# One residual block pair on Trainium2: a bank of its own for each tile of the first pair, another split of the first loads, and a new order of the units

**Profiler page.** The page is one execution under the profiler, slowest core; times in us unless marked ns, Lnnn a source line. Parts: engine busy times, 40 slices in busy tenths (PEclk is TensorE's granted clock), DMA queues, the critical chain, the costliest instruction groups (busy, mean ns, idle before and its releaser), DMA issues.

```text
span 210.0 us, 3252 instructions
## 1 busy us (share of the span) xinstructions
PE 205.1 (98%) x1197; PEld 179.4 (85%) x1197; DVE 133.2 (63%) x206; ACT 115.8 (55%) x191; POOL 0.2 (0%) x4
## 2 busy tenths in 40 slices
PE   7998999999999999999999999999999999999994
PEld 2777888888888999988889899998988999988894
DVE  1757896789780786876545886759585656324802
ACT  4578880698570937329627663426494743158700
POOL 0000000000000000000000000000000000000000
PEclk9999999999999999999999999999999999999999
DMA  5988867610000045005550042030021100000202
GB/s 176 269 325 235 311 208 181 217 64 0 0 0 3 0 149 161 0 0 165 143 189 0 2 124 72 0 94 0 5 100 50 55 0 0 0 3 0 101 0 100
DMA packets 8754, 18.37 MB, mean 88 GB/s; under 512 B 2274, under 2 KB 2786, under 8 KB 8610
## 3 DMA queue, kind: packets, MB, share of 16 engines
q1 hardware_dynamic: 8448, 17.64, 27.0%
q10 hardware_dynamic: 290, 0.52, 0.8%
HBM read 16.07 MB, written 2.10 MB: 87 GB/s over the span
## 4 chain that ended last, share of the span: by engine, by line
PE 90%; DMA 3%; DVE 2%; SPq 2%; ACT 1%; issue 1%
PE ps_c L331 7%; PE ps_c L332 7%; PE ps_c L333 7%; PE ps_d L332 7%; PE ps_d L331 7%; PE ps_d L333 7%; PE ps_b L332 6%; PE ps_b L331 6%; PE ps_b L333 6%; PE ps_a L354 6%; PE ps_a L358 6%; PE ps_a L364 6%; PE ps_a L378 3%; DMA b_raw<-b_dram 3%; PE ps_w L439 3%; PE ps_w L331 1%
## 5 line engine op out<-in xcount | busy, mean ns | idle before, releaser
L332 PE MATMUL ps_b<-h_lo,w_hi 128*128 128x256 f32 (+1 forms) x104 | 30.3, 292 | 0.0
L331 PE MATMUL ps_b<-h_hi,w_hi 128*128 128x256 f32 (+1 forms) x104 | 30.3, 292 | 0.0
L333 PE MATMUL ps_b<-h_hi,w_lo 128*128 128x256 f32 (+1 forms) x104 | 30.3, 291 | 0.0
L1121 DVE SCALAR_TENSOR_TENSOR w_sum<-ps_w,wo_raw 128x512 f32<-128x512 f32 x24 | 16.5, 686 | 19.3 <-PE ps_w L439 19.2
L819 ACT ACTIVATE h_hi<-ps_a 128x512 fp32r<-128x512 f32 x28 | 15.6, 590 | 23.2 <-PE ps_a L378 23.2
L828 ACT ACTIVATE g_full<-ps_c,bias_sb 128x512 f32<-128x512 f32 x32 | 21.9, 684 | 11.0 <-PE ps_c L333 10.1
L1138 DVE TENSOR_TENSOR g_lo<-g_full,g_hi 128x512 fp32r<-128x512 f32 x28 | 19.1, 688 | 12.4 <-ACT g_hi L838 12.2
L1132 DVE SCALAR_TENSOR_TENSOR h_lo<-ps_a,h_hi 128x512 fp32r<-128x512 f32 x28 | 18.6, 684 | 12.0 <-ACT h_hi L819 12.0
L332 PE MATMUL ps_d<-g_lo,fc_hi 128*128 128x256 f32 (+1 forms) x80 | 25.7, 321 | 0.0
L331 PE MATMUL ps_d<-g_hi,fc_hi 128*128 128x256 f32 (+1 forms) x80 | 25.7, 321 | 0.0
L333 PE MATMUL ps_d<-g_hi,fc_lo 128*128 128x256 f32 (+1 forms) x80 | 25.6, 320 | 0.0
(11 more groups left out here) (132 smaller groups left out, 378.5 us busy)
## 6 DMA issues: line engine op xcount, KB each, us to landing
b_raw<-b_dram SPq DMA_DIRECT2D x7, 512.0 KB, 3.6
f_raw<-f_dram SPq DMA_DIRECT2D x6, 480.0 KB, 4.6
expert_raw<-experts_in_dram SPq DMA_DIRECT2D x8, 256.5 KB, 2.9
x_raw<-x_dram SPq DMA_DIRECT2D x8, 256.0 KB, 4.1
out_dram<-x SPq DMA_DIRECT2D x7, 256.0 KB, 2.1
wo_raw<-wo_dram SPq DMA_DIRECT2D x4, 256.0 KB, 6.7
raw<-fc_dram SPq DMA_DIRECT2D x1, 1024.0 KB, 8.6
raw<-fc_dram SPq DMA_DIRECT2D x1, 768.0 KB, 6.0
```

The lines of the kernel that those rows point to most:

```text
L331: pe.matmul(acc, w[0], v[0], start=start, stop=False, skip_group_check=True)
L332: pe.matmul(acc, w[0], v[1], start=False, stop=False, skip_group_check=True)
L333: return pe.matmul(acc, w[1], v[0], start=False, stop=stop, skip_group_check=True)
L1121: dve.scalar_tensor_tensor(out=w_sum[:, n % 2, :], in0=ps_w[:, :], scalar=ALPHA, in1=wo_raw[:, j, :], op0=ALU.mult, op1=ALU.add).then_inc( ...
```

**Old kernel.**

| | us |
|---|---|
| median of 3 runs (lowest to highest) | 212.05 (211.94 to 212.28) |
| the profiled execution's own time | 211.72 |
| its span | 210.0 |
| TensorE busy in the span, 1197 products | 205.1 (98%) |
| VectorE busy | 133.2 (63%) |
| ScalarE busy | 115.8 (55%) |

**Reference program.**

```python
def layer0(x, expert_ids, wi, wo, ...):          # per batch row: x [256, 256], 8 rows
    hidden_i = jnp.einsum('bsd,fd->bsf', x, wi)   # wi [1024, 256]
    hidden_i += ALPHA * jnp.einsum('bsr,fr->bsf', jnp.einsum('bsd,rd->bsr', x, common_wi_a), common_wi_b)
    hidden_i += _expert_lora(x, expert_ids, experts_wi_a, experts_wi_b)      # rank 16, by row
    hidden_i = jax.nn.relu(hidden_i)
    hidden_o = jnp.einsum('bsf,df->bsd', hidden_i, wo)
    hidden_o += ALPHA * jnp.einsum('bsr,dr->bsd', jnp.einsum('bsf,rf->bsr', hidden_i, common_wo_a), common_wo_b)
    hidden_o += _expert_lora(hidden_i, expert_ids, experts_wo_a, experts_wo_b)
    return hidden_o

def layer1(x, indices, fc1_w, fc1_b, fc2_w, fc2_b, experts_w, experts_b):
    h = jax.nn.gelu(jnp.einsum('bnd,hd->bnh', x, fc1_w) + fc1_b, approximate=False)
    shared = jnp.einsum('bnh,sh->bns', h, fc2_w) + fc2_b                     # 192 columns
    expert_x = jnp.einsum('bnh,bph->bnp', h, experts_w[indices]) + experts_b[indices][:, None, :]   # 64 columns
    return jnp.concatenate([shared, expert_x], axis=-1)

x = x + layer0(x, itok_B_0_7, ...)
return x + layer1(x, itok_B_0_15, ...)
```

**Modification.**

- In the first pair each of the eight tiles of the hidden layer has a PSUM bank: tile 0 ps_w, 1 ps_b, 2 and 3 ps_c, 4 and 5 ps_d, 6 and 7 ps_a. The low-rank intermediate of every pair is in ps_a[1], which tile 7 waits for.
- ScalarE requests the first eighth of wi, ahead of the indices; SP requests the other one and the other quarters, the last of them behind the b1 factors.
- `a_first(c)` makes the products of tiles 0 and 1 by operand: both hi by hi, then both lo weights, then both lo x. In the kernel before, each tile had its three products in turn.
- The lists of all engines have a new order from then on; the work in them is the same.

```diff
@@ -125,10 +125,10 @@
         def a_bank(p, i):
-            return (ps_c + ps_d)[i - 2] if p == 0 and 2 <= i < 6 else ps_a[i % 2]
-
-        def low_bank(p):
-            return ps_b if p == 0 else ps_a[1]
+            return ([ps_w, ps_b] + ps_c + ps_d + ps_a)[i] if p == 0 else ps_a[i % 2]
+
+
+        low_bank = ps_a[1]
         ps_b0 = [ps_b, ps_w]
@@ -187,25 +187,27 @@
             def load_first_x(c):
                 sp.dma_start(x_raw[:, 0, c, :], x[0, :, c * T2:(c + 1) * T2]).then_inc(in_x[c], 16)
-            def load_first_wi(c):
-                sp.dma_start(first_wi_raw(c), first_wi(wi, c)).then_inc(in_first_wi[c], 16)
+            def load_first_wi():
+                sp.dma_start(first_wi_raw(1), first_wi(wi, 1)).then_inc(in_first_wi[1], 16)
             def load_wi(j):
                 sp.dma_start(raw[:, j * FJ * D:(j + 1) * FJ * D], wi[:, j, :]).then_inc(in_wi[j - 1], 16)
+            first_rows = []
+
+            def of_first(table, u):
+                return table[bass.ds(first_rows[u], 1), :, :].rearrange("a p n -> (a p) n")
+
             def load_first_factors():
                 sp.wait_ge(in_idx, 16)
-                rows = [row0(u) for u in range(2)]
-
-                def of(table, u):
-                    return table[bass.ds(rows[u], 1), :, :].rearrange("a p n -> (a p) n")
-
+                first_rows.extend(row0(u) for u in range(2))
                 for u in range(2):
-                    sp.dma_start(a1_raw[:, 0, u, :], of(a1_table, u)).then_inc(in_a1[0], 16)
-                sp.dma_start(b1_raw[:, :], of(b1_table, 0)).then_inc(in_b1, 16)
-                sp.dma_start(expert_raw[:, 0:F], of(b1_table, 1)).then_inc(in_b1_second, 16)
-                for u in range(2):
-                    sp.dma_start(ab2_raw(u), of(ab2_table, u)).then_inc(in_ab2[u], 16)
+                    sp.dma_start(a1_raw[:, 0, u, :], of_first(a1_table, u)).then_inc(in_a1[0], 16)
+                sp.dma_start(b1_raw[:, :], of_first(b1_table, 0)).then_inc(in_b1, 16)
+                sp.dma_start(expert_raw[:, 0:F], of_first(b1_table, 1)).then_inc(in_b1_second, 16)
+
+            def load_ab2(u):
+                sp.dma_start(ab2_raw(u), of_first(ab2_table, u)).then_inc(in_ab2[u], 16)
             def load_a1(p):
                 if p >= 2:
@@ -280,44 +282,47 @@
                 sp.dma_start(out[q, :, at:at + T], x1[:, q % 2, 1, v * T:(v + 1) * T]).then_inc(out_stored, 16)
             load_first_x(0)
-            load_first_wi(0)
             load_first_x(1)
-            load_first_wi(1)
+            load_first_wi()
             load_wi(1)
+            load_wi(2)
             load_first_factors()
+            load_wi(3)
+            load_ab2(0)
             load_wo(0)
             load_wo(1)
             load_a1(1)
+            load_ab2(1)
+            load_b1(2)
+            load_x(1)
             load_wo(2)
-            load_b1(2)
-            load_biases()
-            load_f2(2)
             load_wo(3)
-            load_x(1)
             load_fc1()
             load_b1(3)
+            load_a1(2)
+            load_f2(2)
+            load_fc2()
             load_expert(0)
-            load_f2(3)
-            load_fc2()
-            load_a1(2)
+            load_biases()
             load_b1(4)
             load_x(2)
+            load_f2(3)
+            load_expert(1)
             load_b1(5)
+            load_a1(3)
             load_f2(4)
-            load_a1(3)
-            load_expert(1)
-            store(0, 0)
             load_f2(5)
-            store(0, 1)
-            load_expert(2)
             load_x(3)
             load_b1(6)
             load_b1(7)
+            load_expert(2)
             load_f2(6)
-            load_f2(7)
+            store(0, 0)
+            store(0, 1)
+            load_expert(3)
             store(1, 0)
             store(1, 1)
-            load_expert(3)
+            load_f2(7)
             store(2, 0)
             store(2, 1)
             store(3, 0)
@@ -332,34 +337,43 @@
                 pe.matmul(acc, w[0], v[1], start=False, stop=False, skip_group_check=True)
                 return pe.matmul(acc, w[1], v[0], start=False, stop=stop, skip_group_check=True)
+            def a_first(c):
+
+                def tiles(t, v, start=False):
+                    for o in range(FJ):
+                        w = slice((c * FJ + o) * P, (c * FJ + o + 1) * P)
+                        pe.matmul(a_bank(0, o)[:, :], t[:, 0, w], v[:, c, :], start=start, stop=False,
+                                  skip_group_check=True)
+
+                pe.wait_ge(x_rounded, c + 1)
+                pe.wait_ge(first_wi_rounded[c], 1)
+                tiles(wi_hi, x_hi, c == 0)
+                pe.wait_ge(first_wi_ready, c + 1)
+                tiles(wi_lo, x_hi)
+                pe.wait_ge(x_ready, c + 1)
+                tiles(wi_hi, x_lo)
+
             def a_half(p, i, c):
                 j, o = i // FJ, i % FJ
                 if c == 0:
-                    if p == 0 and i >= 6:
-
-                        pe.wait_ge(h_ready, i - 5)
-                    elif p:
+                    if p:
                         pe.wait_ge(h_ready, FC * p + i - 1)
-                    if i == 1 and p:
+                    if i == (1 if p else FC - 1):
                         pe.wait_ge(low_ready, p + 1)
-                    if p == 0 and j and o == 0:
+                    if p == 0 and o == 0:
                         pe.wait_ge(wi_rounded, j)
                 w = slice((c * FJ + o) * P, (c * FJ + o + 1) * P)
-                if i == 0:
+                if p and i == 0:
                     pe.wait_ge(x_rounded, DC * p + c + 1)
-                if p == i == 0:
-                    pe.wait_ge(first_wi_rounded[c], 1)
                 pe.matmul(a_bank(p, i)[:, :], wi_hi[:, j, w], x_hi[:, c, :], start=c == 0, stop=False,
                           skip_group_check=True)
-                if i == 0:
+                if p and i == 0:
                     pe.wait_ge(x_ready, DC * p + c + 1)
                 pe.matmul(a_bank(p, i)[:, :], wi_hi[:, j, w], x_lo[:, c, :], start=False, stop=False,
                           skip_group_check=True)
-                if p == i == 0:
-                    pe.wait_ge(first_wi_ready, c + 1)
-                if p == 0 and j and o == c == 0:
+                if p == 0 and o == c == 0:
                     pe.wait_ge(wi_ready, j)
                 pe.matmul(a_bank(p, i)[:, :], wi_lo[:, j, w], x_hi[:, c, :], start=False, stop=False,
                           skip_group_check=True)
@@ -388,16 +402,15 @@
                 for u in range(2):
                     t = slice(u * T, (u + 1) * T)
                     for c in range(DC):
-                        pe.matmul(low_bank(p)[:, t], a1[:, u, c, :], x_hi[:, c, t], start=u == c == 0, stop=False,
+                        pe.matmul(low_bank[:, t], a1[:, u, c, :], x_hi[:, c, t], start=u == c == 0, stop=False,
                                   skip_group_check=True)
-                        mm = pe.matmul(low_bank(p)[0:K2, t], a1[:, u, c, 0:K2], x_lo[:, c, t], start=False,
+                        mm = pe.matmul(low_bank[0:K2, t], a1[:, u, c, 0:K2], x_lo[:, c, t], start=False,
                                        stop=u == c == 1, skip_group_check=True)
                 mm.then_inc(low_done, 1)
             def unit_b0(k):
                 if k == 0:
-                    pe.wait_ge(low_ready, 1)
                     pe.wait_ge(h_ready, 3)
                     pe.wait_ge(a2_ready, 2)
                 if k % FJ == 0:
@@ -519,10 +532,8 @@
                 mm.then_inc(d1_done, 1)
             warm_up()
-            a_half(0, 0, 0)
-            a_half(0, 1, 0)
-            a_half(0, 0, 1)
-            a_half(0, 1, 1)
+            a_first(0)
+            a_first(1)
             a_base(0, 2)
             unit_low(0)
             a_base(0, 3)
@@ -544,190 +555,190 @@
             unit_b0(3)
             unit_b0(4)
             unit_b0(5)
+            unit_low(1)
             unit_b0(6)
+            a_base(1, 0)
             unit_b0(7)
-            unit_low(1)
-            a_base(1, 0)
-            unit_b0_experts(0)
-            unit_b0_experts(1)
             a_experts(1, 0)
             a_base(1, 1)
-            fold(2, 0)
             a_experts(1, 1)
             a_base(1, 2)
-            fold(2, 1)
+            unit_b0_experts(0)
             a_experts(1, 2)
             a_base(1, 3)
+            unit_b0_experts(1)
+            a_experts(1, 3)
+            a_base(1, 4)
+            fold(2, 0)
+            a_experts(1, 4)
+            a_base(1, 5)
             unit_c(0, 0)
             unit_c(0, 1)
-            a_experts(1, 3)
-            fold(2, 2)
-            unit_b(2, 0)
+            fold(2, 1)
+            a_experts(1, 5)
+            a_base(1, 6)
             unit_c(0, 2)
...
@@ -765,7 +776,7 @@
             def round_low(p):
                 act.wait_ge(low_done, p + 1)
```

(309 more changed lines are left out.)

204 lines of the change are left out of this document (84 added, 120 removed).

**After the run.** New time over old: 0.9913, so faster.

| | before | changed |
|---|---|---|
| median, us (lowest to highest, 6 runs each) | 211.99 (210.96 to 212.28) | 209.86 (209.81 to 210.02) |
| the profiled execution's own time | 211.72 | 209.87 |
| its span | 210.0 | 208.1 |
| TensorE busy | 205.1 | 203.9 |

The ratio is 0.9913, with a 95% interval of 0.989 to 0.9936: faster by 2.1 us. The time also spreads less, 0.2 us against 1.3. The forecast was 210.5 in a range of 209.8 to 211.7, so the time lies in it, near its lower edge.

The account below looks back on a forecast made before the run. TensorE was taken to bound the kernel. Losses ahead of 20 us summed to about 1.85 us, of which nearly 0.4 stays, so 1.5 us gained gave a forecast of 210.5 us, range 209.8 to 211.7.

Parts of the forecast that it names:

- The bound: Whole kernel: TensorE is never idle between 20 and 200 us, so a new order of later units can only lose there.
- The wait for b1: Experts' product waiting for the second b1: 0.82 us lost; rounding would start near 11 instead of 11.83, leaving nearly 0.4.
- The start: First product, at 5.24 us: it starts 0.23 us behind the warm-up, counted among the losses to be won.
- The products by operand: Second and third product start 0.51 and 0.34 us after the one before, 0.39 too much; x_lo and wi_lo needed later.
- The banks: Tile 6 waits at 17.96 us for a bank, near 0.4 us in steps; its own bank removes this.
- wi's second quarter: Wait in the first products: they reach this quarter sooner, but it stands earlier in its queue; wait left as it was.
- The strongest way to the other side: Second ab2 factor holds the second layer's first unit, later places wait some tenths; 2 us of them would give 212.6 us.
- the 0.4 that stays: Experts' product: can begin at 15.3 us while TensorE is free at 14.9, so nearly 0.4 us of loss remains.

**Why the prediction was right, and where its sum was off.**

The change took the time from 211.99 to 209.86 us, a ratio of 0.9913 (0.989 to 0.9936). The main cause is that TensorE's waits between its first product and 20 us are gone: in the profiled executions its first product of unit_b0, behind the last tile of the first pair, starts at 19.45 us instead of 21.29, and the 1.84 us of that lead are still 1.86 at the last product. Three parts share the gain about equally, each priced by undoing it alone in the changed kernel: with wi's first eighth requested by SP again the kernel took 210.65 (0.79 more), with the banks shared again 210.52 (0.66 more), with the first products tile by tile again 210.45 (0.59 more). That these add up to 2.04, near the 2.13 us, is partly chance, since they lean on each other. With wi's last quarter ahead of b1 again it took 209.97, and with the old order of all later units 209.88, which are no differences that these runs can tell from none.

**The bound.** The prediction said that TensorE is the bound, that nothing can be won behind 20 us, where it is never idle, and that all the gain must come from the waits ahead of that. This held. With the new first part and the old order behind it the kernel took 209.88, the changed kernel 209.86.

**The wait for b1: the gain was right in kind, its cause wrong, its size too small.** b1 are the low-rank factors of the pair's two batch rows, which ScalarE rounds; TensorE waited 0.82 us for the second. The prediction had the rounding start at 11 instead of 11.83, because wi's last quarter no longer stood ahead of it, and left 0.4 us of the wait. (It took that as the time from the end of TensorE's modelled busy time; from start to start, as the 0.82 was counted, its own figures leave nearer 0.6.) The rounding started at 10.25, and nothing was left: the second factor was ready at 14.52, TensorE came at 14.80. The reason given failed altogether: with the quarter put back ahead of b1 its rounding started at 9.91. What had brought it forward is the request for wi's first eighth: put back on SP, it set the rounding to 11.92 and brought 0.86 us of waiting back in the profiled execution, with the quarter still behind b1. So it was luck that b1 came early enough: another part of the same change did it. Asking for the loads in this way in the kernel before, with nothing else changed, gave b1's rounding at 10.48 and a median of 211.01 beside 211.84, but with an interval of the ratio that reaches 1.0011.

How that request does it is open. It is not that b1 is asked for sooner: SP requested it at 6.61 in the changed kernel and at 5.63 in the kernel before, and the rounding began 3.6 and 6.2 us later. The DMA engines moved 376 GB/s from 4 to 6 us in the changed kernel and 271 with the eighth on SP, then stood more than half idle in the changed kernel (busy share 0.45 from 6 to 8 us), so b1 met an almost empty queue. But from 4 to 10 us both kernels moved about the same, 1.78 and 1.74 MB, so the mean rate alone does not explain the landing.

**The start: wrong sign.** The prediction counted the 0.23 us between the warm-up and the first product as won. The first product started at 5.43 instead of 5.24, 0.42 of misjudgment. The eighth of wi came no earlier for being asked for first (it was cast at 4.93, before at 4.80), and the first half of x landed at 4.74 instead of near 3.4, since the eighth, asked for at the same moment through another queue, shared the DMA engines with it: x landed by 3.40 to 3.49 in the three kernels with both on SP's queue, and at 4.70 to 4.76 in the six with the eighth on ScalarE's. The Trainium skill says in "DMA: Bandwidth & Descriptors", section "Queues, rings and completion order", that each DMA engine takes turns between the queue rows that have work for it. The trace agrees: 3.4 with SP's queue alone loading data, 4.74 with two.

**The products by operand: 0.39 forecast, 0.33 in the traces.** The prediction counted the losses of the second and third product in the kernel before, 0.39. The fourth lost 0.1 more there, and in the changed kernel the second product still came 0.39 behind the first, 0.16 too late; the others start 0.23 apart. Undone in the changed kernel the part costs more, 0.59, because x lands later there: tile by tile, the second product started 0.91 behind the first, against 0.51 in the kernel before.

**The banks: near 0.4 forecast, 0.5 to 0.66 measured.** The prediction took one gap, that of tile 6, for this part, and counted it from start to start. It left out that the product behind a wait is late too: in the kernel before tile 6 started at 17.96, and its second product followed by 0.33, not 0.23:

```profile
18.29 0.39 PE L358 MATMUL ps_a<-x_lo,wi_hi 128*128 128x512 f32 x1
```

With shared banks in the changed kernel the first product of unit_b0 started 0.56 later in the trace, and the median was 0.66 higher.

**wi's second quarter: left as it was, and it went.** The prediction kept this wait on both sides. The casting of this quarter began at 7.71 before and at 6.48 in the changed kernel, and TensorE no longer waited for its rest. Before, two steps there took 0.26 more than twice 0.23:

```profile
8.75 0.40 PE L358 MATMUL ps_c<-x_lo,wi_hi 128*128 128x512 f32 x1
...
9.13 0.50 PE L364 MATMUL ps_c<-x_hi,wi_lo 128*128 128x512 f32 x1
...
9.47 0.39 PE L354 MATMUL ps_c<-x_hi,wi_hi 128*128 128x512 f32 x1
```

**The strongest way to the other side**, that the second ab2 factor, requested behind wo and a1, would hold the first products with wo, and that the new order would leave waits later on, did not come. TensorE went from the last products of the hidden layer's tiles, at 18.98, to the first with wo at 19.45 without a gap, and is never idle from 20 to 200 us.

In the profiled executions the gain is 1.85 us (211.72 to 209.87) against 1.5 forecast, whose terms add up to 1.44 (0.23, 0.39, 0.82 and 0.4, less the 0.4 that stays). The errors make up the rest: 0.5 for b1 (the 0.4 and 0.1 in the products behind it), 0.26 for wi's second quarter and 0.1 for the banks on one side, 0.42 for the start and 0.06 for the first products on the other. So the sum was too small by 0.35 us, and would have been by more had the start not been misjudged the other way. By the medians the gain is 2.13; the further 0.3 lies in the kernel before, whose profiled execution was that much faster than its median.

**What to carry to other kernels.**

When one engine is busy throughout, a changed order can't win there; count the waits of the stage where it isn't, and measure them from start to start against the steady step, with the product behind the wait. For a wait on a transfer, don't reckon with the order of the requests alone: moving a quarter of the weights behind the needed factors changed nothing, while a single 128 KB request from another engine changed the landing of all that followed. Look at what the DMA engines do in the stretch ahead, and for holes in it. Products ordered by operand pay where the operands become ready one after another, and the more so the later the last of them is.

**What the runs showed of the hardware that was not expected.**

- One request from ScalarE's queue at the very start, beside SP's, goes with a higher rate of the first transfers: from 4 to 6 us 372 to 381 GB/s in six kernels that had it, and 285, 271 and 231 GB/s in the three that had all of the requests up to 3.3 us on SP, but for the few bytes of the indices (one traced execution each). The number of bytes in flight doesn't explain it, as the kernel with the eighth on SP between the halves of x had asked for the same bytes by 3.5 us. Why it is so was not found. The Trainium skill says in "DMA: Bandwidth & Descriptors", section "Issuing engines are not separate DMA queues", that starting transfers from several engines saves only the sequencer's time to start them. Such time is saved here: SP requests wi's second quarter at 2.13 us instead of 2.60. No run separates these 0.47 us from the second queue.
- The kernels with all of the first requests on SP spread widely (before 1.3 us over 6 runs, 2.1 and 1.55 us in the two experiments, the 1.55 in part for what comes next), the changed kernel 0.2 us. In their traces TensorE waits for something that a transfer feeds, so variation in landing can reach the time.
- A late first product can cost more than its lateness. In a run of 212.08 us (both halves of x and then both eighths of wi requested by SP) TensorE was idle for 1.43 us behind the warm-up, and its first products ran 0.42 to 0.43 us apart until 9.14 us, at the lower clock level (1.2 GHz by that distance), instead of 0.23: some 1.25 us lost, about as much as that run lay above three of the other four. Whether the clock had risen in between no row shows. This may also be what set three of ten runs 1.2 to 1.9 us above the median in two kernels with the request on ScalarE's queue (only the requests changed, and the first products tile by tile); in both TensorE waits again ahead of the second product (0.23 and 0.41 us in their traces). No trace of such a run of theirs was taken. None of 23 runs of the changed kernel and of the variants that kept its requests by ScalarE and its products by operand did this.
